# Attention row sums on one Trainium2 core: one more tile of a unit goes into the running sum by an accumulating transfer

## The chip, the cores and the metric

The kernel runs on one core of one Trainium2 chip. The metric is the device time of one execution in microseconds (us). A core has these engines, each with its own instruction stream, kept in step by semaphores: TensorE (PE; PEld is its weight load), VectorE (DVE), ScalarE (ACT), GpSimd (POOL) and SyncE (SP). DMA transfers are issued by SyncE and by GpSimd, and run on 16 DMA engines that all issuers share.

## The reference, cut to what matters

Two layers over x of shape (4, 56, 56, 256), float32. The change lies in the first, where every image is attention over its 3136 tokens with 8 heads of 32:

```python
qkv = jnp.einsum('bhwc,cd->bhwd', x, w_qkv)                  # x group-normed
attn = jnp.einsum('bnqd,bnkd->bnqk', q * scale, k * scale)
attn = jax.nn.softmax(attn, axis=-1)
out = jnp.einsum('bnqk,bnkd->bnqd', attn, v)
```

The softmax is computed as exp(score - 40) without a maximum, and the attention output is divided by the sum of these exponentials over all 3136 keys. The row sums are that sum.

## The kernel before, in words

Part A (to about 300 us) makes q, k and v and stores them in DRAM. Part B is the attention, about 300 to 2760 us. Part C is the second layer.

**Units and tiles.** Part B works in 56 units (UNITS). A unit is one image, one group of four heads and one chunk of 448 queries; 7 chunks make a group, two groups an image. A unit has 25 key tiles (NK), numbered kt = 0 to 24: 24 of 128 keys, and the last, kt = 24, of 64 keys. The program is unrolled; tile number n = 25 u + kt runs through all units without a break.

**What a tile does.** TensorE computes the scores of the four heads (`score_tile`, L1211, 12 matmuls). ScalarE takes the exponential in two instructions, head 0 alone and then heads 1 to 3 (`exp`, L1414), and writes the result to `prob[:, n % RING]`, a ring of RING = 8 slots. Two tiles later TensorE multiplies the slot with the values (`weighted_values`, L1221). VectorE adds the slot to one of two running sums (`add_probs`): `total` takes even tiles, `other` odd ones. The first additions take two tiles at once (kt = 1: tiles 0 and 1 into `total`, kt = 3: tiles 2 and 3 into `other`, L1266), each later one takes one tile (kt = 4 to 23, L1270). So VectorE has 22 additions a unit (ADDS = NK - 3), each of 128 x 1792 elements.

**The last tile.** Tile 24 is not added by VectorE. GpSimd issues a DMA with accum_op add of 64 x 1792 elements from the ring slot into `total` (`merge_last_tile`, L1543). It waits for the exponentials of tile 24 and for VectorE's addition of tile 22, the last one into `total`.

**After a unit.** GpSimd issues a second accumulating DMA, `other` into `total`, 128 x 1792 (`merge_accumulators`, L1551), after VectorE's last addition and the landing of tile 24. Two units later TensorE sums `total` over the partitions (`merged_sums`, L1240), ScalarE copies the result (`copy_sums`, L1281), and the sums go to DRAM and back in another shape (L1555, L1557), are inverted by VectorE at kt = 9 (L1480), go out and come back broadcast (L1562, L1567) and scale the output of the unit at kt = 17.

**GpSimd's order in a unit u**, one issue after another, each behind its own waits: tile 24 of unit u - 1 (L1543); sums of u - 2 to DRAM and back (L1555, L1557); `other` into `total` of u - 1 (L1551); inverses of u - 2 (L1562, and four of L1567).

**What frees a ring slot.** Before ScalarE writes tile n it waits for the matmuls that read tile n - 8, and for whatever adds tile n - 8: VectorE's addition, or for tile 24 the landing of its transfer (`last_merged`). As n - 8 = tile 24 for kt = 7 of the next unit, ScalarE's tile 7 waits for that landing.

**SyncE** loads queries for each unit, and at the first unit of each group (l = 0 and l = NC = 7 of an image) all keys and values for the group after it, 10 key and 5 value transfers (`load_k`, L1164 and L1166).

A second path, `exact()`, runs only where the scores could overflow. It is not taken here.

Of the kernel before, what the change touches and what calls it, by code (L numbers as in the profile page):

```python
# [36 lines left out]
ALU = mybir.AluOpType  # L37
# [15 lines left out]
NK = (T + P - 1) // P  # L53
# [79 lines left out]
START = 1  # L133
# [941 lines left out]
def part_b(nc, ctx, k, B, d, after):  # L1075
# [7 lines left out]

    ADDS = NK - 3
    SINGLE = 6
# [12 lines left out]
    with ExitStack() as banks:  # L1098
# [23 lines left out]
    inverted, scaled = sem("inverted", "DVE"), sem("scaled", "DVE")  # L1122
    last_merged, merged, sums_stored, sums_loaded, inv_stored, inv_loaded = [ctx.enter_context(nc.semaphore("b_" + name)) for name in (
        "last_merged", "merged", "sums_stored", "sums_loaded", "inv_stored", "inv_loaded")]
    att_stored = [sem(f"att_stored{s}") for s in range(2)]
# [117 lines left out]

    def row_sums(pe, u, in_total, in_other, side, ring):

        pe.wait_ge(added, START + ADDS * (u + 2))
        pe.wait_ge(exps, START + 2 * NK * (u + 2))
        sum_ps = scores[:, 3 * side, 0:CW]
        for a, kept in enumerate((total[:, in_total], other[:, in_other])):
            for h in range(HG):  # L1250
                nc.tensor.matmul(sum_ps[h * HD:(h + 1) * HD], k["ones"][:], kept[:, h, :],
                                 start=a == 0, stop=False)
        for h in range(HG):
            last = nc.tensor.matmul(sum_ps[h * HD:(h + 1) * HD], k["ones_last"][:], prob[:, ring, h, :],
                                    start=False, stop=True)
        last.then_inc(summed, 1)

    def add_probs(dve, u, in_total, in_other, kt, ring):

        if kt in (0, 2, NK - 1):  # L1260
            return
        a = kt // 2 if kt < 4 else kt % 2
        out = other[:, in_other] if a else total[:, in_total]
        dve.wait_ge(exps, START + 2 * (NK * (u + 1) + kt + 1))
        if kt < 4:
            nc.vector.tensor_tensor(out, prob[:, ring(kt - 1)], prob[:, ring(kt)], ALU.add).then_inc(added, 1)  # L1266
        else:

            dve.wait_ge(added, START + ADDS * (u + 1) + added_with(kt) - 2 + (kt == 5))
            nc.vector.tensor_tensor(out, out, prob[:, ring(kt)], ALU.add).then_inc(added, 1)  # L1270
# [36 lines left out]
    with nc.Block() as block:  # L1307
# [16 lines left out]
        def _(pe):  # L1324
# [5 lines left out]
            def fast():  # L1330
# [37 lines left out]
                u = UNITS - 1  # L1368
                row_sums(pe, u, u % 3, u % 2, 0, (NK * UNITS - 1) % RING)

            def exact():
                def unit(b, g, u, slot, use):
# [17 lines left out]
                    weighted_values(pe, u, g, NK - 1, (NK - 1) % RING)  # L1390
                    row_sums(pe, u, slot, slot, 1, (NK - 1) % RING)

# [12 lines left out]
        def _(act):  # L1405
# [5 lines left out]
            def fast():  # L1411
# [6 lines left out]
                for n in range(NK * UNITS):  # L1418
                    u, kt = divmod(n, NK)
                    act.wait_ge(scored, START + n + 1)  # L1420
                    if n >= RING:
                        v, j = divmod(n - RING, NK)
                        act.wait_ge(pv_done, START + NK + n - RING + 1)
                        if j == NK - 1:
                            act.wait_ge(last_merged, 16 * (v + 1))
                        else:
                            act.wait_ge(added, START + ADDS * (v + 1) + added_with(j))
# [34 lines left out]
        def _(dve):  # L1462
# [5 lines left out]
            def fast():  # L1468
                dve.sem_inc(added, ADDS)
                for u in range(UNITS):  # L1470
                    for kt in range(NK):
                        if kt == 1 and u > 2:
                            dve.wait_ge(summed, START + 1 + u - 2)
                        if kt == 3 and u > 1:
                            dve.wait_ge(merged, 16 * (u - 1))
                        add_probs(dve, u, u % 3, u % 2, kt, lambda j: (NK * u + j) % RING)
                        v = unit_at(u, kt, INVERT_AT, LATE_INVERT)
# [10 lines left out]
            def exact():  # L1488
                def unit(b, g, u, slot, use):
# [17 lines left out]
                    for kt in range(NK + 2):  # L1507
                        if kt < NK:
                            m = keys(kt)
                            dve.wait_ge(scored, START + 2 * NK * u + NK + kt + 1)  # L1510
                            if kt >= RING:
                                dve.wait_ge(pv_done, START + NK * (u + 1) + kt - RING + 1)
                                dve.wait_ge(added, START + ADDS * (u + 1) + added_with(kt - RING))
                            for hs, of in sides(kt):
                                v.tensor_tensor(prob[0:m, kt % RING, hs, :], scores[0:m, of, 0:CW],
                                                all_max[0:m, hs, :], ALU.subtract).then_inc(shifted, 1)
                        if kt >= 2:
                            add_probs(dve, u, slot, slot, kt - 2, lambda j: j % RING)
                    copy_out(dve, v.tensor_copy, u, slot, use)
                    copy_sums(dve, v.tensor_copy, u, 1)  # L1520
                    invert_all(dve, u, slot)

                dve.sem_inc(added, ADDS)
                with dve.Fori(0, B) as i:
# [8 lines left out]
        def _(pool):  # L1533
# [5 lines left out]
            def fast():  # L1539
                def merge_last_tile(u):  # L1540
                    pool.wait_ge(exps, START + 2 * NK * (u + 2))
                    pool.wait_ge(added, START + ADDS * (u + 1) + added_with(NK - 3))
                    pool.dma_start(total[0:KLAST, u % 3], prob[0:KLAST, (NK * (u + 1) - 1) % RING], accum_op=ALU.add) \  # L1543
                        .then_inc(last_merged, 16)

                def merge_accumulators(u):
                    pool.wait_ge(added, START + ADDS * (u + 2))
                    pool.wait_ge(last_merged, 16 * (u + 1))
                    if u:
                        pool.wait_ge(merged, 16 * u)  # L1550
                    pool.dma_start(total[:, u % 3], other[:, u % 2], accum_op=ALU.add).then_inc(merged, 16)  # L1551
# [18 lines left out]
                for u in range(1, UNITS):  # L1570
                    merge_last_tile(u - 1)
                    if u > 1:
# [68 lines left out]
```

## Time and profile before

| | us |
|---|---|
| median of 3 runs | 3064.75 (3059.82 to 3066.3) |
| the profiled execution | 3060.22 |
| its span, first to last instruction | 3058.5 |

The profiled execution is 4.5 us under the median. What follows is read from it: the page gives busy time per engine over the whole span; views of a stretch give it for a stretch; the view of waits tells which engine waited for which; the timelines give every instruction's start. An instruction's length is longer than the distance to the next start where two overlap, as they do on VectorE and ScalarE here, so rates are read from start to start.

### The profile page before, as it was taken

The numbers are of one execution on the slowest core, as the hardware profiler recorded it, in microseconds if no ns is written. First come the engines' busy times: TensorE is split into PE (matmuls) and PEld (weight loads), VectorE is DVE, ScalarE is ACT, GpSimd is POOL, SyncE is SP. The second block draws the span as 40 slices with busy tenths as digits, with TensorE's granted clock in tenths as the row PEclk, the third lists the DMA queues.
The fourth block names the chain that finished last, engine by engine and source line by source line (L and its number), as shares of the span: only waits on it lengthen the run. The fifth ranks groups of instructions, "written<-read, shape, count | busy, mean of one in ns | idle before, by whom it ended". The sixth has DMA issues, their size and how long they took to land.

```text
span 3058.5 us, 76763 instructions
## 1 busy us (share of the span) xinstructions
PE 2970.7 (97%) x32412; PEld 1391.3 (45%) x32412; DVE 2784.4 (91%) x2002; ACT 2716.8 (89%) x3444; POOL 438.7 (14%) x589
## 2 busy tenths in 40 slices
PE   7998999999999999999999999999999999996999
PEld 6887333333333333333333333333333333335887
DVE  5764899999999999999999999999999999996554
ACT  5655999999999999999999999999999999992444
POOL 2222011111111111111111111111111111123220
PEclk9999999999999999999999999999999999997999
DMA  8887432243224322432243224322432224324432
GB/s 304 305 304 298 146 56 48 52 123 59 50 50 123 59 50 51 122 59 50 50 123 59 50 56 117 59 52 49 123 59 54 51 54 101 56 42 145 150 115 73
DMA packets 144444, 302.01 MB, mean 99 GB/s; under 512 B 19732, under 2 KB 116464, under 8 KB 143088
## 3 DMA queue, kind: packets, MB, share of 16 engines
q1 hardware_dynamic: 119472, 207.72, 19.9%
q0 software_dynamic: 24640, 89.53, 17.7%
q8 instruction: 250, 4.10, 0.5%
q14 instruction: 82, 0.67, 0.1%
HBM read 117.67 MB, written 103.81 MB: 72 GB/s over the span
## 4 chain that ended last, share of the span: by engine, by line
ACT 58%; issue 18%; PE 11%; DMA 1%; DVE 1%; POOL 1%; SPq 0%; ACTq 0%; DVEq 0%; POOLq 0%
ACT b_prob L1414 57%; PE c_bank L262 2%; PE c_bank L264 2%; PE c_bank L263 2%; PE b_scores L1240 2%; DMA b_total<-b_prob 1%; PE c_bank L875 1%; PE c_bank L831 1%; PE b_scores L1211 1%; PE b_out L1221 1%; PE c_bank L863 0%; DVE b_total L1270 0%; DVE b_other L1270 0%; POOL c_att_low L976 0%; ACT b_sums L1281 0%
## 5 line engine op out<-in xcount | busy, mean ns | idle before, releaser
L1414 ACT ACTIVATE b_prob<-b_scores 128x448 f32<-128x448 f32 (+1 forms) x2800 | 2378.9, 919 | 20.8 <-PE b_scores L1211 16.8
L1221 PE MATMUL b_out<-b_prob,b_v_st 128*32 128x448 f32 x11200 | 1342.6, 551 | 0.8 <-ACT b_att L1276 0.6
L1211 PE MATMUL b_scores<-b_q_st,b_k_st 32*128 32x448 f32 x16800 | 1235.8, 395 | 15.3 <-DMA b_k_st<-k_scratch 11.1
L1211 PEld LDWEIGHTS b_scores<-b_q_st,b_k_st 32*128 32x128 f32 x16800 | 694.5, 183 | 1055.6 <-ACT b_prob L1414 930.0
L1270 DVE TENSOR_TENSOR b_other<-b_other,b_prob 128x1792 f32<-128x1792 f32 x560 | 1132.1, 2022 | 5.9
L1270 DVE TENSOR_TENSOR b_total<-b_total,b_prob 128x1792 f32<-128x1792 f32 x560 | 1129.7, 2017 | 0.4 <-ACT b_prob L1414 0.4
L1221 PEld LDWEIGHTS b_out<-b_prob,b_v_st 128*32 128x32 f32 x11200 | 227.6, 108 | 439.5 <-issue 429.4
L1543 POOL DMA_DIRECT2D b_total<-b_prob x55 | 46.7, 849 | 1219.7 <-ACT b_prob L1414 1200.8
L931 ACT ACTIVATE c_fg<-c_bank,c_bias_fg 32x448 f32<-32x448 f32 x56 | 35.1, 626 | 122.0 <-PE c_bank L264 121.3
L1567 POOL DMA_DIRECT2D b_inv<-inv_scratch x220 | 109.8, 504 | 118.6 <-DMA inv_scratch<-b_inv_few 111.5
L598 DVE SCALAR_TENSOR_TENSOR a_parts<-a_bank,a_parts 128x448 fp32r<-128x448 f32 x112 | 69.8, 624 | 62.4 <-ACT a_parts L495 62.4
L1266 DVE TENSOR_TENSOR b_total<-b_prob 128x1792 f32<-128x1792 f32 x56 | 113.0, 2019 | 14.7 <-ACT b_prob L1414 14.7
L1266 DVE TENSOR_TENSOR b_other<-b_prob 128x1792 f32<-128x1792 f32 x56 | 113.5, 2026 | 7.6 <-ACT b_prob L1414 7.5
L1562 POOL DMA_DIRECT2D inv_scratch<-b_inv_few x55 | 31.1, 566 | 475.8 <-DVE b_inv_few L1480 475.8
L262 PE MATMUL a_bank<-a_xn_high,a_w_high 128*128 128x448 f32 x224 | 86.3, 385 | 10.1 <-POOL a_xn_low L538 9.8
L1031 DVE TENSOR_TENSOR c_yn_low<-c_yn,c_yn_high 128x896 fp32r<-128x896 f32 x28 | 30.6, 1093 | 69.8 <-ACT c_yn_high L925 69.8
L495 ACT ACTIVATE a_parts<-a_bank 128x448 fp32r<-128x448 f32 x112 | 61.0, 545 | 28.4 <-PE a_bank L264 21.8
L264 PE MATMUL a_bank<-a_xn_high,a_w_low 128*128 128x448 f32 x224 | 82.5, 368 | 0.0
L263 PE MATMUL a_bank<-a_xn_low,a_w_high 128*128 128x448 f32 x224 | 82.5, 368 | 0.0
L976 POOL TENSOR_TENSOR c_att_low<-c_att,c_att_high 128x896 fp32r<-128x896 f32 x28 | 60.1, 2150 | 145.4 <-ACT c_att_high L920 145.3
L1557 POOL DMA_DIRECT2D b_inv_few<-sums_scratch x55 | 31.5, 572 | 315.8 <-DMA sums_scratch<-b_sums 315.8
L538 POOL TENSOR_TENSOR a_xn_low<-a_xn,a_xn_high 128x896 fp32r<-128x896 f32 x28 | 59.3, 2120 | 76.5 <-ACT a_xn_high L476 76.5
(143 smaller groups left out, 2022.4 us busy)
## 6 DMA issues: line engine op xcount, KB each, us to landing
b_total<-b_other POOLq DMA_DIRECT2D x55, 896.0 KB, 6.9
q_scratch<-a_parts SPq DMA_DIRECT2D x56, 448.0 KB, 7.2
k_scratch<-a_parts SPq DMA_DIRECT2D x56, 448.0 KB, 7.1
b_q_st<-q_scratch SPq DMA_DIRECT2D x56, 448.0 KB, 3.4
b_total<-b_prob POOLq DMA_DIRECT2D x55, 448.0 KB, 6.5
a_x_in<-in_x SPq DMA_DIRECT2D x28, 448.0 KB, 7.3
xT_scratch<-a_xT SPq DMA_DIRECT2D x4, 3136.0 KB, 10.2
att_scratch<-b_att SPq DMA_DIRECT2D x56, 224.0 KB, 1.9
```

What stands on the lines that cost most here:

```text
L262: nc.tensor.matmul(out, lh, rh, start=first, stop=False)
L263: nc.tensor.matmul(out, lh, rl, start=False, stop=False)
L264: return nc.tensor.matmul(out, ll, rh, start=False, stop=last)
L495: nc.scalar.activation(parts[:, n, 0, :], bank_q[i % 3][:, 0:CW], ACT.Copy, scale=SCALE) \
L598: v.scalar_tensor_tensor(out=parts[:, n, 1, :], in0=bank_q[i % 3][:, 0:CW], scalar=SCALE, in1=parts[:, n, 0, :].bitcast(F32), op0=ALU.mult ...
L1211: last = nc.tensor.matmul(scores[:, bank_of(side, h), 0:CW], k_st[g][ks][rows, cols], q_st[rows, slot, qs, :], start=n == 0, stop=n == len ...
L1221: last = nc.tensor.matmul(out_ps[h * HD:(h + 1) * HD, 0:CW], v_st[g][:, kt, h * HD:(h + 1) * HD], prob[:, ring, h, :], start=kt == 0, stop ...
L1240: last = nc.tensor.matmul(sum_ps[h * HD:(h + 1) * HD], k["ones"][:], total[:, u % 3, h, :], start=True, stop=True)
L1266: nc.vector.tensor_tensor(out, prob[:, ring(kt - 1)], prob[:, ring(kt)], ALU.add).then_inc(added, 1)
L1270: nc.vector.tensor_tensor(out, out, prob[:, ring(kt)], ALU.add).then_inc(added, 1)
L1414: nc.scalar.activation(prob[0:m, n % RING, to, :], scores[0:m, of, 0:CW], ACT.Exp, bias=-SHIFT) \
L1567: pool.dma_start(inv[h * HD:(h + 1) * HD, :], d["inv"][u, h:h + 1].broadcast_to([HD, CW])) \
```

## The change

The last full tile, kt = 23, is no longer added to `other` by VectorE but by a third accumulating DMA of GpSimd's queue, 128 x 1792 elements, `prob` slot into `other`. GpSimd issues it ahead of the transfer of tile 24, after the exponentials of tile 23 and VectorE's addition of tile 21 (the last one into `other`). A new semaphore, `tile_merged`, is raised by its landing. ScalarE's tile 6 of the next unit, which writes the same ring slot, waits for it, and so does `merge_accumulators`. VectorE's additions a unit fall from 22 to 21. The last unit keeps VectorE's addition. `exact()` keeps its 22.

```diff
-    ADDS = NK - 3
+    BY_DMA = NK - 2
+    ADDS, EXACT_ADDS = NK - 4, NK - 3
...
                         if j == NK - 1:
                             act.wait_ge(last_merged, 16 * (v + 1))
+                        elif j == BY_DMA:
+                            act.wait_ge(tile_merged, 16 * (v + 1))
                         else:
                             act.wait_ge(added, START + ADDS * (v + 1) + added_with(j))
...
-                        add_probs(dve, u, u % 3, u % 2, kt, lambda j: (NK * u + j) % RING)
+                        if kt != BY_DMA or u == UNITS - 1:
+                            add_probs(dve, u, u % 3, u % 2, kt, lambda j: (NK * u + j) % RING, ADDS)
...
-                def merge_last_tile(u):
+                def merge_last_tiles(u):
+                    pool.wait_ge(exps, START + 2 * (NK * (u + 1) + BY_DMA + 1))
+                    pool.wait_ge(added, START + ADDS * (u + 1) + added_with(BY_DMA - 2))
+                    pool.dma_start(other[:, u % 2], prob[:, (NK * u + BY_DMA) % RING], accum_op=ALU.add) \
+                        .then_inc(tile_merged, 16)
                     pool.wait_ge(exps, START + 2 * NK * (u + 2))
-                    pool.wait_ge(added, START + ADDS * (u + 1) + added_with(NK - 3))
+                    pool.wait_ge(added, START + ADDS * (u + 2))
                     pool.dma_start(total[0:KLAST, u % 3], prob[0:KLAST, (NK * (u + 1) - 1) % RING], accum_op=ALU.add) \
                         .then_inc(last_merged, 16)
...
                 def merge_accumulators(u):
-                    pool.wait_ge(added, START + ADDS * (u + 2))
+                    pool.wait_ge(tile_merged, 16 * (u + 1))
                     pool.wait_ge(last_merged, 16 * (u + 1))
```

The order of GpSimd's issues for one unit in the middle of part B, before (the names are destination<-source, the brackets the semaphores waited on):

```order
L1543 DMA b_total<-b_prob 64x1792 [waits b_added,b_exps]
L1555 DMA sums_scratch<-b_sums 4x448 [waits b_sum_copied]
L1557 DMA b_inv_few<-sums_scratch 128x14 [waits b_sums_stored]
L1551 DMA b_total<-b_other 128x1792 [waits b_merged,b_last_merged,b_added]
L1562 DMA inv_scratch<-b_inv_few 128x14 [waits b_inverted]
```

and in the changed kernel:

```order
L1547 DMA b_other<-b_prob 128x1792 [waits b_added,b_exps]
L1551 DMA b_total<-b_prob 64x1792 [waits b_added,b_exps]
L1563 DMA sums_scratch<-b_sums 4x448 [waits b_sum_copied]
L1565 DMA b_inv_few<-sums_scratch 128x14 [waits b_sums_stored]
L1559 DMA b_total<-b_other 128x1792 [waits b_merged,b_last_merged,b_tile_merged]
L1570 DMA inv_scratch<-b_inv_few 128x14 [waits b_inverted]
```

One more transfer stands at the head of the group, and the merge waits for its landing in place of VectorE.

VectorE at the edge between two units, before (the last three additions of one unit and the first two of the next):

```order
L1270 TENSOR_TENSOR b_other<-b_other,b_prob 128x1792 [waits b_added,b_exps]
L1270 TENSOR_TENSOR b_total<-b_total,b_prob 128x1792 [waits b_added,b_exps]
L1270 TENSOR_TENSOR b_other<-b_other,b_prob 128x1792 [waits b_added,b_exps]
L1266 TENSOR_TENSOR b_total<-b_prob 128x1792 [waits b_exps,b_summed]
L1266 TENSOR_TENSOR b_other<-b_prob 128x1792 [waits b_exps,b_merged]
```

and in the changed kernel:

```order
L1271 TENSOR_TENSOR b_other<-b_other,b_prob 128x1792 [waits b_added,b_exps]
L1271 TENSOR_TENSOR b_total<-b_total,b_prob 128x1792 [waits b_added,b_exps]
L1267 TENSOR_TENSOR b_total<-b_prob 128x1792 [waits b_exps,b_summed]
L1267 TENSOR_TENSOR b_other<-b_prob 128x1792 [waits b_exps,b_merged]
```

The addition of tile 23 into `other` is gone, so tile 22 is now followed by tile 1 of the next unit. On VectorE 55 additions go in all; ScalarE and TensorE keep their instructions and their order.

## Rows read from the trace of the kernel before

**Rows 1.** Page: busy time and share of the span by engine.

```profile
PE 2970.7 (97%) x32412; PEld 1391.3 (45%) x32412; DVE 2784.4 (91%) x2002; ACT 2716.8 (89%) x3444; POOL 438.7 (14%) x589
```

**Rows 2.** A stretch of the attention stage: core, us, engines' busy time, PEclk, DMA share, GB/s.

```profile
1600.00:2000.00 400.00, 398.79 (x4684) 152.61 (x4676) 399.06 (x222) 397.63 (x479) 49.09 (x81) 1.00 0.31 66
```

**Rows 3.** Waits 400:2700: who waited for whom, us in total, times, longest.

```profile
PEld b_scores L1211 <- ACT b_prob L1414: 877.8, 1195, 2.0
...
ACT b_prob L1414 <- DMA b_total<-b_prob: 3.9, 5, 1.4
DVE b_other L1266 <- ACT b_prob L1414: 3.7, 5, 1.1
```

**Rows 4.** Timeline of ACT, an ordinary unit's first tiles: start, length, instruction.

```profile
1445.52 0.53 ACT L1281 COPY b_sums<-b_scores 128x448 f32<-128x448 f32 x1 [0.27 <-PE b_scores L1240]
1445.95 9.62 ACT L1414 ACTIVATE b_prob<-b_scores 128x1344 f32<-128x1344 f32 x11
```

**Rows 5.** Timeline of DVE, the same unit's edge.

```profile
1443.09 2.02 DVE L1270 TENSOR_TENSOR b_total<-b_total,b_prob 128x1792 f32<-128x1792 f32 x1
1445.02 2.02 DVE L1270 TENSOR_TENSOR b_other<-b_other,b_prob 128x1792 f32<-128x1792 f32 x1
1446.96 2.02 DVE L1266 TENSOR_TENSOR b_total<-b_prob 128x1792 f32<-128x1792 f32 x1
1448.97 2.03 DVE L1266 TENSOR_TENSOR b_other<-b_prob 128x1792 f32<-128x1792 f32 x1
1450.91 2.02 DVE L1270 TENSOR_TENSOR b_total<-b_total,b_prob 128x1792 f32<-128x1792 f32 x1
```

**Rows 6.** Timeline of POOL there: transfers as GpSimd issues them.

```profile
1445.68 0.84 POOL L1543 DMA_DIRECT2D b_total<-b_prob  x1 [20.20 <-ACT b_prob L1414]
1446.34 0.75 POOL L1555 DMA_DIRECT2D sums_scratch<-b_sums  x1
1452.66 0.57 POOL L1557 DMA_DIRECT2D b_inv_few<-sums_scratch  x1 [5.57 <-DMA sums_scratch<-b_sums]
1453.22 0.92 POOL L1551 DMA_DIRECT2D b_total<-b_other  x1
```

**Rows 7.** Issue to landing, us, min/median/max: L1551's 55 transfers, then L1543's.

```profile
DMA to landing us min/median/max: 6.2/6.9/12.1
...
DMA to landing us min/median/max: 6.4/6.5/9.2
```

**Rows 8.** Stretches in which the two transfers of Rows 6 stream.

```profile
1447.00:1451.00 4.00, 4.00 (x48) 1.38 (x48) 4.00 (x4) 4.00 (x7) 0.09 (x1) 1.00 1.14 115
1455.00:1459.00 4.00, 4.00 (x56) 1.57 (x52) 4.00 (x4) 4.00 (x6) 0.00 (x0) 1.00 0.98 199
```

**Rows 9.** Timeline of ACT where a group's keys are loaded.

```profile
1541.91 28.75 ACT L1414 ACTIVATE b_prob<-b_scores 128x448 f32<-128x448 f32 x34 [1.09 <-DMA b_total<-b_prob]
```

**Rows 10.** DMA issues of two such stretches; SyncE's first key load of the first.

```profile
b_total<-b_other POOLq DMA_DIRECT2D x1, 896.0 KB, 11.4
...
b_total<-b_prob POOLq DMA_DIRECT2D x1, 448.0 KB, 9.2
...
b_total<-b_prob POOLq DMA_DIRECT2D x1, 448.0 KB, 7.8
...
1530.56 0.81 SPq L1164 DMA_DIRECT2D b_k_st<-k_scratch  x2
```

**Rows 11.** Timeline of PE at part B's start, then its clock there and late.

```profile
309.46 1.49 PE L1211 MATMUL b_scores<-b_q_st,b_k_st 32*128 32x448 f32 x12 [0.65 <-ACT b_prob L1414]
...
312.54 1.49 PE L1211 MATMUL b_scores<-b_q_st,b_k_st 32*128 32x448 f32 x12
...
310.00:312.00 2.00, 2.00 (x20) 0.54 (x12) 1.38 (x1) 1.59 (x3) 0.00 (x0) 0.50 1.03 410
318.00:320.00 2.00, 2.00 (x28) 0.81 (x28) 1.70 (x1) 2.00 (x4) 0.00 (x0) 1.00 1.07 411
2755.00:2760.00 5.00, 1.47 (x8) 0.40 (x12) 3.75 (x3) 0.00 (x0) 4.09 (x5) 0.62 0.14 49
```

More of the change, by code:

```diff
@@ L1122, in part_b @@
     inverted, scaled = sem("inverted", "DVE"), sem("scaled", "DVE")
-    last_merged, merged, sums_stored, sums_loaded, inv_stored, inv_loaded = [ctx.enter_context(nc.semaphore("b_" + name)) for name in (
-        "last_merged", "merged", "sums_stored", "sums_loaded", "inv_stored", "inv_loaded")]
+    tile_merged, last_merged, merged, sums_stored, sums_loaded, inv_stored, inv_loaded = [ctx.enter_context(nc.semaphore("b_" + name)) for name in (
+        "tile_merged", "last_merged", "merged", "sums_stored", "sums_loaded", "inv_stored", "inv_loaded")]
     att_stored = [sem(f"att_stored{s}") for s in range(2)]
@@ L1242, in merged_sums, with row_sums @@
         last.then_inc(summed, 1)
-    def row_sums(pe, u, in_total, in_other, side, ring):
-        pe.wait_ge(added, START + ADDS * (u + 2))
+    def row_sums(pe, u, in_total, in_other, side, ring, all_added):
+        pe.wait_ge(added, START + all_added)
         pe.wait_ge(exps, START + 2 * NK * (u + 2))
@@ L1256, in row_sums, with add_probs @@
         last.then_inc(summed, 1)
-    def add_probs(dve, u, in_total, in_other, kt, ring):
+    def add_probs(dve, u, in_total, in_other, kt, ring, adds):
         if kt in (0, 2, NK - 1):
@@ L1267, in add_probs @@
         else:
-            dve.wait_ge(added, START + ADDS * (u + 1) + added_with(kt) - 2 + (kt == 5))
+            dve.wait_ge(added, START + adds * (u + 1) + added_with(kt) - 2 + (kt == 5))
             nc.vector.tensor_tensor(out, out, prob[:, ring(kt)], ALU.add).then_inc(added, 1)
@@ L1368, in fast @@
                 u = UNITS - 1
-                row_sums(pe, u, u % 3, u % 2, 0, (NK * UNITS - 1) % RING)
+                row_sums(pe, u, u % 3, u % 2, 0, (NK * UNITS - 1) % RING, ADDS * (u + 2) + 1)
             def exact():
@@ L1390, in unit @@
                     weighted_values(pe, u, g, NK - 1, (NK - 1) % RING)
-                    row_sums(pe, u, slot, slot, 1, (NK - 1) % RING)
+                    row_sums(pe, u, slot, slot, 1, (NK - 1) % RING, EXACT_ADDS * (u + 2))
                 pe.sem_inc(pv_done, NK)
@@ L1512, in unit @@
                                 dve.wait_ge(pv_done, START + NK * (u + 1) + kt - RING + 1)
-                                dve.wait_ge(added, START + ADDS * (u + 1) + added_with(kt - RING))
+                                dve.wait_ge(added, START + EXACT_ADDS * (u + 1) + added_with(kt - RING))
                             for hs, of in sides(kt):
@@ L1517, in unit @@
                         if kt >= 2:
-                            add_probs(dve, u, slot, slot, kt - 2, lambda j: j % RING)
+                            add_probs(dve, u, slot, slot, kt - 2, lambda j: j % RING, EXACT_ADDS)
                     copy_out(dve, v.tensor_copy, u, slot, use)
@@ L1521, in unit @@
                     invert_all(dve, u, slot)
-                dve.sem_inc(added, ADDS)
+                dve.sem_inc(added, EXACT_ADDS)
                 with dve.Fori(0, B) as i:
@@ L1570, in fast @@
                 for u in range(1, UNITS):
-                    merge_last_tile(u - 1)
+                    merge_last_tiles(u - 1)
                     if u > 1:
```

## The prediction

> **What bounds the kernel now.** I read the page's busy line first [rows 1], then one stretch of the attention stage [rows 2], then its waits [rows 3]. The page has TensorE at 97% and VectorE at 91%, which tells nothing of who sets the pace: inside part B TensorE, VectorE and ScalarE are all busy over 99% of 400 us [rows 2]. The waits decide it. TensorE's weight loads of the scores wait for ScalarE in 1195 tiles, 877.8 us in sum; ScalarE waits for nothing but a transfer, 3.9 us in five places; VectorE waits for ScalarE for 3.7 us at tile 3 (L1266) [rows 3]. So ScalarE sets the pace, and VectorE only just keeps up.
>
> The timelines show how close. On ScalarE the 11 instructions from tile 2's second one to tile 7's end take 9.62 us [rows 4], and 1.70 us is one tile. On VectorE an addition takes 1.93 to 1.94 us from start to start [rows 5], more than a tile, so VectorE falls behind as a unit goes on and catches up at the edge, where 2 additions serve 4 tiles and tile 24 costs it nothing. ScalarE finishes tile 3 near 1448.9, and VectorE begins it at 1448.97 [rows 4, 5]: it has caught up there in every unit, and waited for the tile a little. ScalarE is never held by VectorE.
>
> The other chain at the edge is the transfer of tile 24. GpSimd issues it at 1445.68, as VectorE has ended tile 22 (begun 1443.09, 2.02 long) plus 0.57 us [rows 5, 6]. ScalarE's tile 7 needs its landing. Where keys are loaded the landing took 9.2 us and ScalarE stood 1.09 us [rows 9, 10], so tile 7 needs it 9.2 - 1.09 = 8.1 us after the issue. It mostly takes 6.5 [rows 7], so the spare is 1.6 us a unit. That spare is what this change draws on.
>
> **The VectorE addition removed.** 55 x 1.93 = 106 us of VectorE's work go [rows 5]. None of it is on the path: tile 1 of the next unit starts at about 1445.0 instead of 1446.96, but tile 3 still waits for ScalarE at 1448.9 [rows 4, 5]. From tile 3 on the chain of additions is the same. I cost this at nothing gained, and VectorE stands about 2 us a unit, just before tile 3.
>
> **The added transfer, in an ordinary unit.** It can be issued when VectorE ends tile 21, one addition before the old issue, so 1.93 us ahead of it [rows 5, 6]. Tile 24's transfer can't move forward: it still needs tile 22. Both go into GpSimd's one queue. That this queue serves in turn is seen in the 7 KB store of the sums: issued at 1446.34, right behind tile 24, its landing is what lets the next issue go at 1452.66 [rows 6], 6.3 us later, as late as the 448 KB ahead of it.
> First tile 23 for ScalarE's tile 6: that one comes 1.70 us before tile 7, so it needs the landing 8.1 - 1.7 = 6.4 us after the old issue. The nearest transfer, `other` into `total`, has the same 128 x 1792 elements and lands after 6.9 us, 6.2 at best [rows 7]. 6.9 - 1.93 = 5.0, so 1.4 us are to spare: no stall of its own.
> Then tile 24 behind it. 448 KB stream from about 1447.0 at 115 GB/s, 458.8 / 115 = 4.0 us; 896 KB at 199 GB/s take 917.5 / 199 = 4.6 us [rows 8]. (The 64-row transfer is slower a byte.) From issue to first packet 1447.0 - 1445.68 = 1.3 us, and 6.5 - 1.3 - 4.0 = 1.2 us from there to the landing. Both in a row land tile 24 at 1.3 + 4.6 + 4.0 + 1.2 = 11.1 us after the new first issue, 11.1 - 1.9 = 9.2 after the old issue. Needed at 8.1: ScalarE's tile 7 is **X = 1.1 us late**. Bounds: with the best landing (6.2 - 2.5 = 3.7 us of stream) X = 0.2; with the median landing and all of 6.5 - 1.3 behind it, 6.9 + 5.2 - 1.9 - 8.1 = 2.1.
>
> **How often that counts.** VectorE's chain starts at tile 3, and the stall comes at tile 7, where VectorE is about 1.3 us behind ScalarE (tile 4 begins at 1450.91; three more additions, one of them longer by 0.2, bring tile 7 to 1456.9, ScalarE ended it at 1455.57) [rows 4, 5]. A stall up to 1.3 us does not delay the additions, so neither the next issues. But it moves the next unit's tile 7 back. The next unit's stall is then X less the one before: the stalls alternate, X and 0, or share X, and cost X for two units.
>
> **The six edges where keys are loaded.** The first load goes out at 1530.56 [rows 10], about when tile 23's transfer would (1532.64 - 1.93 = 1530.7). There tile 24 landed 7.8 to 9.2 us after issue [rows 10], about 8.5 over the six, 2.0 more than 6.5; `other` into `total`, issued later in the loads, took up to 12.1 against 6.9, 5.2 more [rows 7]. I take 2.0 for tile 24 again and 1.3 for tile 23, a quarter of the 5.2, since its stream meets the loads at their start: X' = 1.1 + 2.0 + 1.3 = **4.4 us**. Bounds 1.1 + 2.0 = 3.1 and 3.1 + 5.2 = 8.3. A stall this long holds VectorE too, by 4.4 - 1.3, and the unit after has none: X - 4.4 + 3.1 is under 0.
>
> **The sum.** 55 units have both transfers behind them, 6 of them with loads. Six ordinary units before the first such edge give 3 X. Between edges lie 6 ordinary units, the first with no stall, so 3 X, less X at the edge that follows them, five times: 10 X. Thirteen at the end give 6 X. 19 x 1.1 = 21 us; 6 x 4.4 = 26 us; the stalls there now at these edges, about 2.5 of the 3.9 us [rows 3], are in it already. 21 + 26 - 2.5 = +44.5. On the profiled 3060.2 that is 3105, on the median 3064.75 it is **3109 us**. With both bounds: 4 + 19 - 2.5 = +20, so 3085, and 40 + 50 - 2.5 = +87, so 3152.
>
> **Waits behind it.** The sums' store comes behind both transfers, so the inverse's load and the merge go about 9.2 - 6.5 = 2.7 us later. The load was issued at 1452.66 [rows 6], and VectorE comes to tile 9, where it needs it, near 1456.9 + 2 x 1.94 = 1460.8, 8.1 us later; 2.7 less still leaves 5.4. The merge is wanted a unit later. I cost both at nothing; if at the loaded edges that cover is gone, the inverse holds VectorE, which is held by then anyway.
>
> **A page against this.** By `dma_us = 2.0 + bytes / 436e3` (the Trainium skill, DMA: Bandwidth & Descriptors, "Anatomy of one DMA — SWDGE (gpsimd) path") the two transfers would take 4.1 and 3.1 us alone, and in a row, as an estimate, 2.0 + 2.1 + 1.1 = 5.2 us, which would leave no stall at all and the sum at 0. The trace doesn't agree, with 6.9 and 6.5 for accumulating ones [rows 7].
>
> **The rivals.**
> (1) *The transfer is hidden.* If the streams overlap so that the two together take under 8.1 + 1.9 = 10.0 us instead of 11.1, ordinary units have no stall. The 64-row stream leaves something unused (115 against 199 GB/s) [rows 8], which speaks for it; each DMA engine is busy all through both, which speaks against. With 6 edges at about 1 us more: 3060 to 3070, no change.
> (2) *Faster.* VectorE's absence for 2 us of a unit's 43.5 (25 tiles of 1.70 us and two copies) relieves ScalarE's writes. If ScalarE's tile got 2% quicker in these, 0.04 us a unit would be 2 us; only if VectorE were the true pace could it be more, at most some 0.25 us a unit, the time that ScalarE stands for TensorE's sums [rows 4], 14 us: 3051. It decides from where ScalarE waits for VectorE; it nowhere does [rows 3].
> (3) *The clock.* At a loaded edge TensorE stands with ScalarE for about 4 us. The trace has no standstill this long in the run of units; late, where TensorE was busy 1.47 of 5 us, the granted clock fell to 0.62 [rows 11]. At half clock (1.2 GHz) TensorE is the bound: 3.08 us from one tile's scores to the next [rows 11], 1.38 over 1.70. Low for 5 to 20 us costs 2.2 to 9 us, six times 13 to 54: 3122 to 3163. "TensorE: Matmul & The Clock Gate" (the Trainium skill, Part 1) has the array fall to 1.2 GHz after it idled.
> (4) *No alternation.* Should each ordinary stall delay the next issue too, 49 x 1.1 + 26 - 2.5 = +77: 3142.
>
> **Chances.** Forecast 63%, (1) 12%, (2) 4%, (3) 13%, (4) 8%. A measurement can tell about 0.2%, 6 us, from no change. Faster 4%, same 12%, slower 84%. The range leaves out (1) and (2) and the far end of (3): 3078 to 3155.
>
> **What would show it.** In the profile after: ScalarE's waits on b_total<-b_prob total 45 to 50 us, at tile 7, in about every second unit by 1 us and by 3 to 6 at six edges; tile 24's landing near 9 us from its issue (it was 6.5); nearly none on b_other<-b_prob; VectorE idle about 110 us, at L1267, for ScalarE; ScalarE's 1.70 us a tile unchanged; TensorE's clock 1.00. Wrong if landings stay under 8 us (rival 1), if stalls come every unit (4), or if the clock falls at the edges (3).

## The result, and the profile after

| | before | after |
|---|---|---|
| median of 4 runs, us | 3064.14 (3059.82 to 3066.3) | 3089.69 (3087.12 to 3091.29) |
| ratio to before, 95% interval | | 1.0094 (1.0082 to 1.0106) |
| the profiled execution, us | 3060.22 | 3089.02 |
| its span, us | 3058.5 | 3087.2 |

The change makes the kernel 25.6 us slower by the medians, and about 29 us (25 to 32) by the ratio. The two profiled executions differ by 28.7 us in span, and that is the difference the rows below are about.

The busy line of the page answers to [rows 1], and the same stretch of the attention stage to [rows 2]:

```profile
PE 2970.4 (96%) x32412; PEld 1387.7 (45%) x32412; DVE 2682.7 (87%) x1947; ACT 2712.2 (88%) x3444; POOL 489.2 (16%) x644
...
1600.00:2000.00 400.00, 394.08 (x4620) 150.69 (x4620) 377.06 (x210) 391.71 (x473) 57.20 (x90) 1.00 0.42 87
```

VectorE's busy time fell by 101.7 us (2784.4 to 2682.7), about the 106 us of its 55 additions. TensorE and ScalarE have the same work as before, to 5 us. In the stretch VectorE is now busy 377 of 400 us in place of 399, and the other two have lost 5 to 6 us of 400 as well: they stand.

The waits of 400:2700, as in [rows 3] (us in total, times, longest):

```profile
DVE b_other L1267 <- ACT b_prob L1415: 118.5, 53, 2.5
...
ACT b_prob L1415 <- DMA b_total<-b_prob: 25.0, 23, 3.4
...
ACT b_prob L1415 <- PE b_out L1222: 7.9, 9, 0.9
...
DVE b_other L1271 <- ACT b_prob L1415: 5.9, 7, 2.3
...
ACT b_prob L1415 <- PE b_scores L1212: 2.5, 3, 1.4
ACT b_prob L1415 <- DMA b_other<-b_prob: 1.8, 4, 1.1
```

ScalarE waited 3.9 us for a transfer before. Now it is 25.0 us in 23 places for tile 24's. The 7.9 us in 9 places under L1222 stand at the same tile 7 and are the same wait: TensorE's work named there was long done, and ScalarE starts 0.1 us after tile 24's landing in each of them (in one unit issued at 443.98, landed at 453.0, ScalarE's start at 453.11). The 1.8 us are tile 6 waiting for tile 23's transfer. VectorE waits for ScalarE 118.5 us before tile 3's addition, where it waited 3.7: the work it lost became idle time there.

A pair of ordinary units on ScalarE (start, length, instruction, idle before it), and TensorE at the first stall, show the stall and its absence:

```profile
1426.19 33.86 ACT L1415 ACTIVATE b_prob<-b_scores 128x448 f32<-128x448 f32 x40 [0.81 <-DMA b_total<-b_prob]
...
1461.62 41.92 ACT L1415 ACTIVATE b_prob<-b_scores 128x1344 f32<-128x1344 f32 x49
...
1513.82 6.67 ACT L1415 ACTIVATE b_prob<-b_scores 128x448 f32<-128x448 f32 x8 [0.81 <-DMA b_total<-b_prob]
...
1426.79 0.88 PE L1212 MATMUL b_scores<-b_q_st,b_k_st 32*128 32x448 f32 x12 [0.62 <-ACT b_prob L1415]
```

ScalarE stood 0.81 us before tile 7 of one unit (1426.19). The 49 instructions from 1461.62 run through the next unit's tile 7 without a gap, and at 1513.82 the unit after stands 0.81 us again. From stall to stall it is 87.63 us. Two units of before are 2 x 43.48 = 86.96 (the issues of tile 24 at 1445.68 in [rows 6] and at 1532.64 are 86.96 apart, two units). So a gap of ScalarE shown as 0.81 costs 0.67; about 0.14 of each is not lost. From about 2260 us on the stalls are shared instead (0.54, 0.37, 0.53 and 0.65 us in four units in a row).

The 0.14 tells who sets the pace, and it isn't ScalarE, as the prediction had it. In the middle of a unit of the kernel before, TensorE's matmuls and then one exponential of ScalarE:

```profile
1473.31 0.88 PE L1211 MATMUL b_scores<-b_q_st,b_k_st 32*128 32x448 f32 x12
1474.12 0.96 PE L1221 MATMUL b_out<-b_prob,b_v_st 128*32 128x448 f32 x8
1475.01 0.88 PE L1211 MATMUL b_scores<-b_q_st,b_k_st 32*128 32x448 f32 x12
...
1474.24 0.55 ACT L1414 ACTIVATE b_prob<-b_scores 128x448 f32<-128x448 f32 x1
```

TensorE goes from scores to values to the next scores without a gap, 1.70 us a tile (1473.31 to 1475.01); in a whole ordinary unit it stands 0.13 us. It does not wait for ScalarE in between: the scores at 1475.01 start 0.22 us after head 0's exponential, which frees their bank, has ended (1474.24 + 0.55), but at the stall above, where TensorE did wait, 0.06 after it (1426.73 to 1426.79). ScalarE begins a tile 0.05 us after its scores end (1473.31 + 0.88 = 1474.19, then 1474.24). After the stall the scores were ready, and there ScalarE's next two tiles came 1.62 and 1.60 us apart. So TensorE's 1.70 is the pace, and ScalarE has a little to spare. The 877.8 us of [rows 3] are the weight loads' waits, which overlap matmuls still running, and not waits of the matmuls. What a stall of ScalarE costs is by how much it makes TensorE late: TensorE stood 0.62 us before 1426.79.

The transfers' times from issue to landing, min/median/max, tile 23's (L1547) and then tile 24's (L1551), to hold against [rows 7]:

```profile
DMA to landing us min/median/max: 6.3/6.5/9.4
...
DMA to landing us min/median/max: 8.8/9.0/11.7
```

Tile 24's went from 6.5 to 9.0 us, and tile 7 needs it at 8.1.

The first edge with key loads is the worst one. On ScalarE, then on TensorE, then the stretches with TensorE's clock (PEclk is the third number from the end):

```profile
631.32 1.73 ACT L1415 ACTIVATE b_prob<-b_scores 128x448 f32<-128x448 f32 x2 [3.44 <-DMA b_total<-b_prob]
633.46 1.73 ACT L1415 ACTIVATE b_prob<-b_scores 128x448 f32<-128x448 f32 x2 [0.41 <-PE b_scores L1212]
636.53 1.73 ACT L1415 ACTIVATE b_prob<-b_scores 128x448 f32<-128x448 f32 x2 [1.35 <-PE b_scores L1212]
638.99 28.93 ACT L1415 ACTIVATE b_prob<-b_scores 128x448 f32<-128x448 f32 x34 [0.73 <-PE b_scores L1212]
...
631.91 1.49 PE L1212 MATMUL b_scores<-b_q_st,b_k_st 32*128 32x448 f32 x12 [3.41 <-ACT b_prob L1415]
...
634.99 1.49 PE L1212 MATMUL b_scores<-b_q_st,b_k_st 32*128 32x448 f32 x12
...
626.00:632.00 6.00, 2.59 (x32) 0.74 (x24) 4.69 (x3) 2.42 (x4) 0.14 (x1) 0.93 0.97 218
632.00:639.00 7.00, 7.00 (x56) 2.62 (x60) 4.76 (x3) 4.50 (x6) 1.34 (x2) 0.57 1.03 330
```

ScalarE stood 3.44 us, TensorE 3.41, and then the granted clock was 0.57 on average over 7 us: most of that time at the lower of its two levels, 1.2 GHz (0.50), the rest at 2.4 GHz (1.00). Scores took 1.49 us in place of 0.88, and ScalarE waited another 0.41 + 1.35 + 0.73 = 2.5 us for them. At the other five edges ScalarE stood 1.5 to 2.2 us and TensorE 1.3 to 2.0, and the clock stayed.

**The sum of it.** ScalarE's stalls in the whole span are 26.8 + 7.9 + 1.8 = 36.5 us on transfers, in 39 places, and 2.5 for the clock; less 3.9 before, less 39 x 0.14 = 5.5: 29.6 us, against 28.7 measured. The stalls at tiles 6 and 7, and the fall of the clock behind one of them, account for the whole change.

### The profile page after: what moved, and what is told of

Read it like the earlier page. It is cut to its first block, busy times and chain, and to the rows that moved or that the text cites. A ratio compares the mean times of both kernels' runs of the same rounds, so it can differ in the third digit from the quotient of the medians.

```text
span 3087.2 us, 76763 instructions
## 1 busy us (share of the span) xinstructions
PE 2970.4 (96%) x32412; PEld 1387.7 (45%) x32412; DVE 2682.7 (87%) x1947; ACT 2712.2 (88%) x3444; POOL 489.2 (16%) x644
## 3 DMA queue, kind: packets, MB, share of 16 engines
q0 software_dynamic: 32560, 139.99, 25.6%
## 4 chain that ended last, share of the span: by engine, by line
ACT 41%; issue 22%; PE 15%; DMA 7%; DVE 5%; POOL 1%; ACTq 0%; SPq 0%; DVEq 0%; POOLq 0%
ACT b_prob L1415 40%; DMA b_total<-b_prob 6%; DVE b_total L1271 4%; PE b_out L1222 3%; PE b_scores L1212 3%; PE c_bank L262 2%; PE c_bank L264 2%; PE c_bank L263 2%; DVE b_other L1271 1%; PE b_scores L1241 1%; PE c_bank L875 1%; PE c_bank L831 1%; PE c_bank L863 0%; DMA b_other<-b_prob 0%; POOL c_att_low L976 0%
## 5 line engine op out<-in xcount | busy, mean ns | idle before, releaser
L1415 ACT ACTIVATE b_prob<-b_scores 128x448 f32<-128x448 f32 (+1 forms) x2800 | 2374.4, 919 | 55.6 <-DMA b_total<-b_prob 26.8
L1222 PE MATMUL b_out<-b_prob,b_v_st 128*32 128x448 f32 x11200 | 1343.4, 551 | 0.8 <-ACT b_att L1277 0.7
L1271 DVE TENSOR_TENSOR b_total<-b_total,b_prob 128x1792 f32<-128x1792 f32 x560 | 1129.0, 2016 | 0.4 <-ACT b_prob L1415 0.3
L1271 DVE TENSOR_TENSOR b_other<-b_other,b_prob 128x1792 f32<-128x1792 f32 x505 | 1022.4, 2025 | 11.7 <-ACT b_prob L1415 5.9
L1222 PEld LDWEIGHTS b_out<-b_prob,b_v_st 128*32 128x32 f32 x11200 | 227.6, 108 | 437.7 <-issue 427.6
L1547 POOL DMA_DIRECT2D b_other<-b_prob x55 | 49.4, 898 | 1107.5 <-ACT b_prob L1415 957.9
```

Of the source, the lines that this page charges most:

```text
L1222: last = nc.tensor.matmul(out_ps[h * HD:(h + 1) * HD, 0:CW], v_st[g][:, kt, h * HD:(h + 1) * HD], prob[:, ring, h, :], start=kt == 0, stop ...
L1415: nc.scalar.activation(prob[0:m, n % RING, to, :], scores[0:m, of, 0:CW], ACT.Exp, bias=-SHIFT) \
```

## The experiments

All ran beside the kernel before on the same chip. Its median was 3060.3 us beside the first four, 3061.0 beside the next four, 3060.8 beside the last two; ratios are to these.

**The removal alone.** Nothing adds tile 23:

```diff
                         elif j == BY_DMA:
-                            act.wait_ge(tile_merged, 16 * (v + 1))
+                            act.wait_ge(added, START + ADDS * (v + 1) + added_with(j - 1))
...
-                    pool.dma_start(other[:, u % 2], prob[:, (NK * u + BY_DMA) % RING], accum_op=ALU.add) \
-                        .then_inc(tile_merged, 16)
```

> One part alone: VectorE's addition of tile 23 is gone in 55 units and nothing takes its place, so tile 23 is left out of those row sums. My theory (the new transfer delays tile 24's, and that alone costs): 3060 to 3066 us, like the kernel before; ScalarE waits 2 to 4 us in all on b_total<-b_prob; VectorE idle some 2 us a unit at L1267. Rival A (the shorter VectorE chain or its idle time itself costs): 3080 to 3090. Rival B (less VectorE work does speed ScalarE, and the change hid it): under 3055.

Measured 3061.6 us, ratio 1.0004 (0.9995 to 1.0014). VectorE at the unit's edge:

```profile
1442.98 2.01 DVE L1271 TENSOR_TENSOR b_total<-b_total,b_prob 128x1792 f32<-128x1792 f32 x1
1444.91 2.01 DVE L1267 TENSOR_TENSOR b_total<-b_prob 128x1792 f32<-128x1792 f32 x1
1448.87 2.03 DVE L1267 TENSOR_TENSOR b_other<-b_prob 128x1792 f32<-128x1792 f32 x1 [1.94 <-ACT b_prob L1415]
```

Tile 1's addition starts right after tile 22's, 2 us earlier than in [rows 5], and tile 3's where it did: it waits 1.94 us for ScalarE. 106 us of VectorE's work are worth nothing, and taking them away does no harm either. Rivals A and B fall. The row sums of this version leave tile 23 out.

**The transfer alone.** VectorE keeps all 22 additions, and a copy of the transfer goes into a spare buffer:

```diff
+                    pool.wait_ge(exps, START + 2 * (NK * (u + 1) + NK - 1))
+                    pool.wait_ge(added, START + ADDS * (u + 1) + added_with(NK - 4))
+                    if u:
+                        pool.wait_ge(tile_merged, 16 * u)
+                    pool.dma_start(all_max[:], prob[:, (NK * u + NK - 2) % RING], accum_op=ALU.add) \
+                        .then_inc(tile_merged, 16)
```

> The other part alone: the kernel before with all 22 additions on VectorE, plus a transfer of tile 23's slot, same size, same place in GpSimd's queue and the same wait of ScalarE's tile 6, accumulating into a buffer nobody reads. My theory: as the changed kernel, 3085 to 3095 us, tile 24's landing 9.0 us from issue, stalls at tile 7 in every second unit of about 0.9. Rival A (it was VectorE's missing work): 3062 to 3068. Rival C (DMA traffic slows the engines evenly): slower than before without stalls at tile 7.

Measured 3093.2 us, ratio 1.0111 (1.0094 to 1.0128). Tile 24's landing, and ScalarE's waits in 400:2720:

```profile
DMA to landing us min/median/max: 8.9/9.1/11.3
...
ACT b_prob L1414 <- DMA b_total<-b_prob: 27.6, 28, 3.2
...
ACT b_prob L1414 <- PE b_out L1221: 7.0, 8, 0.9
```

The whole loss is there, with the stalls of the changed kernel; the two ratios (1.0111 and 1.0094) don't differ clearly. The transfer costs, and VectorE's relief gives nothing back that shows.

**Half the bytes.** Only heads 0 and 1 of tile 23 are transferred:

```diff
-                    pool.dma_start(other[:, u % 2], prob[:, (NK * u + BY_DMA) % RING], accum_op=ALU.add) \
+                    pool.dma_start(other[:, u % 2, 0:2], prob[:, (NK * u + BY_DMA) % RING, 0:2], accum_op=ALU.add) \
```

> One size changed: the transfer of tile 23 carries heads 0 and 1 only (128 x 896), so the row sums of heads 2 and 3 lack tile 23. My theory (time in the one queue): its stream is about 2.2 us in place of 4.5, tile 24 lands near 9.0 - 2.2 = 6.8 us after issue, under the 8.1 needed; no stall in ordinary units, 0 to 1 us at the six edges with key loads: 3061 to 3069. Rival C (number of transfers or their fixed cost counts, not bytes): landing stays over 8.1, 3080 or more.

Measured 3067.6 us, ratio 1.0026 (1.0017 to 1.0036). The issues (KB each, median us to landing), then the waits:

```profile
b_other<-b_prob POOLq DMA_DIRECT2D x55, 448.0 KB, 4.2
b_total<-b_prob POOLq DMA_DIRECT2D x55, 448.0 KB, 6.9
...
ACT b_prob L1415 <- DMA b_total<-b_prob: 7.6, 6, 1.9
```

Tile 24 lands at 6.9 where 6.8 was expected, and all six stalls (1.0 to 1.9 us, where I had expected up to 1) stand at the edges with loads. So it is the time of the stream in the queue, and not the number of transfers. The stalls are not all of the 7 to 8 us: of the 7.7 by which this profiled execution is longer than the one before, 3.5 lie in part B, and the rest mainly in part A (4.5 us), which the edit doesn't touch. The row sums of heads 2 and 3 leave tile 23 out.

**A longer queue.** A third transfer between the two:

```diff
+                    pool.dma_start(all_max[:, 0:2], prob[:, (NK * u + BY_DMA) % RING, 0:2], accum_op=ALU.add) \
+                        .then_inc(tile_merged, 16)
...
-                            act.wait_ge(tile_merged, 16 * (v + 1))
+                            act.wait_ge(tile_merged, 32 * (v + 1))
```

> One cost enlarged: the changed kernel with a third transfer between the two, half of tile 23's slot (128 x 896, about 2.2 us of stream) accumulated into a buffer nobody reads. X, the lateness of tile 24 in ordinary units, goes from 0.9 to about 3.1 us. My theory (a stall moves the next unit's need back, but only as long as it is under the 1.3 us by which VectorE trails ScalarE at tile 7; a longer one delays the additions too): about X - 1.3 = 1.8 us in every unit, 55 x 1.8 = 99 us and some 2 us more at each of the six edges: 3060 + 110 = 3170, 3155 to 3185. Half of X each unit without that limit: 3060 + 85 + 12 = 3157 or less. No sharing at all: 3060 + 170 = 3230 or more.

Measured 3196.6 us, ratio 1.0436 (1.0413 to 1.0459): 136 us, over my 95 to 125. ScalarE in two early units and two late ones, then TensorE and its clock in the first of them, tile 24's landing, and two waits:

```profile
553.39 3.35 ACT L1415 ACTIVATE b_prob<-b_scores 128x448 f32<-128x448 f32 x4 [2.09 <-DMA b_total<-b_prob]
557.83 1.73 ACT L1415 ACTIVATE b_prob<-b_scores 128x448 f32<-128x448 f32 x2 [1.09 <-PE b_scores L1212]
559.86 28.92 ACT L1415 ACTIVATE b_prob<-b_scores 128x448 f32<-128x448 f32 x34 [0.30 <-PE b_scores L1212]
...
599.25 33.86 ACT L1415 ACTIVATE b_prob<-b_scores 128x448 f32<-128x448 f32 x40 [0.98 <-DMA b_total<-b_prob]
...
2164.49 33.87 ACT L1415 ACTIVATE b_prob<-b_scores 128x448 f32<-128x448 f32 x40 [1.18 <-DMA b_total<-b_prob]
...
2210.00 5.49 ACT L1415 ACTIVATE b_prob<-b_scores 128x448 f32<-128x448 f32 x7 [1.17 <-DMA b_total<-b_prob]
...
553.99 0.88 PE L1212 MATMUL b_scores<-b_q_st,b_k_st 32*128 32x448 f32 x12 [1.88 <-ACT b_prob L1415]
...
556.28 1.49 PE L1212 MATMUL b_scores<-b_q_st,b_k_st 32*128 32x448 f32 x12
...
554.00:558.00 4.00, 4.00 (x36) 1.67 (x40) 3.27 (x3) 2.91 (x4) 1.48 (x2) 0.63 0.57 116
...
DMA to landing us min/median/max: 11.2/11.4/13.6
...
DVE b_other L1271 <- ACT b_prob L1415: 47.2, 52, 3.1
...
ACT b_prob L1415 <- PE b_scores L1212: 24.5, 28, 1.4
```

Tile 24 lands 11.4 us after its issue, so X is 11.4 - 8.1 = 3.3 us, and my rule gives 3.3 - 1.3 = 2.0 in every unit. The late units show just that: from tile 7 to tile 7 it is 2210.00 - 2164.49 = 45.51 us, 2.0 over 43.48. Each ordinary unit from 1940 to 2860 us takes 45.3 to 45.6, but for two that follow a longer stall (44.7 and 46.6) and the unit at part C's loads. Tile 6 stands there as well, for the added transfer (0.71 and 0.97 us in these two). Half of X each, the sharing without limit, would be 1.65, and no sharing 3.3. VectorE now waits for ScalarE 47.2 us in the middle of units (L1271), where it waited 5.9: that is the limit of 1.3 us at work.

The early units look like an alternation, 2.09 and then 0.98 us here (in most pairs 1.9 to 2.4 and 1.0 to 1.5), but it comes with the clock, which I left out. After TensorE had stood only 1.88 us the granted clock fell, to 0.63 on average in 554:558; the scores took 1.49 us, and ScalarE lost 1.09 + 0.30 us more. The unit behind such a fall has the small stall. Where the clock stayed, at 1060.88 (1.98 us) and at 1798.28 (1.96), the next unit stood 2.17 and 2.03 again. Such waits for scores are 24.5 us of the total, of the size of the miss (26 us over the 3170 that I had in the middle); the smaller stalls behind them give part of it back.

**Key loads away from the edge.** The next group's keys and values are loaded after tile 11:

```diff
-            load_k(b, 1)
             for l in range(U):
...
-                if l == NC:
+                if l in (0, NC):
+                    sp.wait_ge(scored, START + per_unit * u + 11)
                     sp.wait_ge(pv_done, START + NK * (u + 1))
-                    if more:
+                    if l == 0:
+                        load_k(b, 1)
+                    elif more:
                         load_k(b + 1, 0)
```

> The changed kernel with the key and value loads of the next group issued after tile 11 of the unit in place of its first tile, so that they meet neither transfer at the unit's edge. My theory: the seven places with loads turn into ordinary units; ScalarE's stalls there fall from 13 us in six to about 0.4 each, and the one fall of TensorE's clock (at 631 us, 2.5 us) goes: 3089.7 - 11 to 14, 3075 to 3080. Rival D (the edges cost for another reason, such as the new group's own first tiles): 3087 to 3092.

Measured 3078.6 us, ratio 1.0065 (1.0048 to 1.0082). ScalarE's waits in 400:2720:

```profile
ACT b_prob L1417 <- DMA b_total<-b_prob: 19.6, 33, 1.1
...
ACT b_prob L1417 <- PE b_out L1224: 8.1, 9, 1.0
...
ACT b_prob L1417 <- DMA b_other<-b_prob: 0.6, 1, 0.6
```

The longest is 1.1 us where it was 3.4. Of the 0.94% that the change costs, 0.29%, some 9 us (3 to 15 by the two intervals; 11 by the medians), were the loads' at the edges; 0.65%, 20 us, are left: 28.3 us of gaps shown in 43 places, less 0.14 each, are 22. The edges are not quite ordinary without the loads: at three of the six tile 24 still landed after 9.9 to 10.05 us (9.0 elsewhere), and ScalarE stood 1.0 to 1.1.

**Another tile.** Tile 22 by transfer, into `total` after tile 20; VectorE ends with 23 into `other`, and tile 24 goes there:

```diff
-    BY_DMA = NK - 2
+    BY_DMA = 22
...
+        if by_dma and kt > BY_DMA:
+            a = 1
...
-                    pool.dma_start(other[:, u % 2], prob[:, (NK * u + BY_DMA) % RING], accum_op=ALU.add) \
+                    pool.dma_start(total[:, u % 3], prob[:, (NK * u + BY_DMA) % RING], accum_op=ALU.add) \
...
-                    pool.dma_start(total[0:KLAST, u % 3], prob[0:KLAST, (NK * (u + 1) - 1) % RING], accum_op=ALU.add) \
+                    pool.dma_start(other[0:KLAST, u % 2], prob[0:KLAST, (NK * (u + 1) - 1) % RING], accum_op=ALU.add) \
```

> Another tile by transfer: tile 22 instead of 23, added to total and issued right after VectorE's addition of tile 20, some 3.9 us ahead of the old issue instead of 1.9; tile 23 stays with VectorE, and tile 24's transfer goes into other after it. VectorE has as little work as in the changed kernel, GpSimd's queue as many bytes. My theory (only the head start of the stream counts): tile 22 streams until about 2 us after the old issue, tile 24 lands near 7.2 us after its own, 0.7 us before tile 7 needs it; ordinary stalls gone, 1 to 1.5 us at the six edges with key loads: 3062 to 3070. Rival C (bytes in the queue or their contention cost, wherever they stand): 3085 to 3095.

Measured 3070.0 us, ratio 1.0030 (1.0019 to 1.0041). GpSimd's issues in one unit, and the landings of tile 24:

```profile
1442.71 0.90 POOL L1556 DMA_DIRECT2D b_total<-b_prob  x1 [17.05 <-ACT b_prob L1424]
1446.77 0.83 POOL L1560 DMA_DIRECT2D b_other<-b_prob  x1 [3.16 <-DVE b_other L1280]
...
DMA to landing us min/median/max: 6.6/6.9/9.4
```

The same bytes in the same queue, issued 4.06 us ahead, leave tile 24 at 6.9 us. No unit without other loads stalls. The six edges do, by 0.8 to 1.6 us, 6.8 in sum (one of them stands under the values' matmul, as above). One more stall, of 3.25 us at 2544.49, stands behind a landing of 11.8 us of tile 22's transfer, issued at 2532.55: SyncE had put out seven loads of part C between 2526.6 and 2530.2. TensorE's clock fell after it, and that unit took 48.14 us, 4.7 over 43.48. That the loads cause it is argued from their place, and no run moves them. Rival C, a loss of 3085 or more wherever the bytes stand, falls: in ordinary units they cost nothing. Contention with SyncE's loads does cost, and here it is about all that is left.

**The same with late key loads.** Both edits together:

> Tile 22 by transfer (the run that measured 3070.0) with the key and value loads after tile 11 of the unit. My theory: nothing is left of what the transfer costs, the five stalls of 0.8 to 1.6 us at the edges go, and it is back at the kernel before: 3060 to 3065, no faster, though VectorE has 106 us less to do. If something else of the transfer costs: 3067 to 3071.

Measured 3062.8 us, ratio 1.0010 (1.0000 to 1.0020). Back at the kernel before, within 0.2%: with the queue's time out of the way the change is worth nothing, either way. In the profiled execution it is so by balance. The edges stand 0.28 and 0.20 us at most, less than in the kernel before, and the stall beside part C's loads is there again (2.94 us, behind a landing of 11.5), in a unit 4.3 us over 43.48.

**Using what was freed.** In three runs VectorE also takes the copy of the row sums from ScalarE, ahead of tile 1's addition:

```diff
+                        if kt == 1 and u > 1:
+                            if u > 2:
+                                dve.wait_ge(sums_stored, 16 * (u - 2))
+                            copy_sums(dve, nc.vector.tensor_copy, u - 2, (NK * u + SUMS_AT + 1) % 2)
```

> A version meant to beat both: tile 22 by transfer as in the run before, and the copy of the row sums out of PSUM (0.86 us of every unit on ScalarE with its wait, 0.43 a start to start) taken by VectorE ahead of tile 1's addition, in the time that the transfer set free. My theory: ScalarE sets the pace, so 53 x 0.86 = 46 us go; tile 7 comes 0.86 us earlier, so tile 24's landing leaves no spare and a stall of 0.1 to 0.3 a unit and 2 at the edges comes back, 15 to 25 us: 3030 to 3040. Rival E (VectorE, with the copy, or TensorE waiting for it, becomes the bound): 3045 to 3065.

> The run before with the key and value loads after tile 11 of the unit. My theory: the edges' stalls, about 2 us at six places and their clock risk, go: 10 to 14 us under the run before. Rival D (VectorE or TensorE is the bound there): within 5 us of it.

> The changed kernel (tile 23 by transfer) with the copy of the row sums on VectorE. My theory, a test of how stalls share out: ScalarE's unit is 0.86 us shorter, so tile 24 is 0.86 us later against tile 7: 0.9 + 0.86 = 1.8 for two units, 0.9 a unit in place of 0.45. Half of the 46 us saved is given back: 3089.7 - 46 + 23, 3062 to 3072. Without the sharing (rival: every unit stalls in full) all of it would be given back: 3085 to 3095.

Measured 3075.7 us with tile 22 (1.0048, 1.0031 to 1.0064), 3071.8 with late keys on top (1.0031, 1.0020 to 1.0043), 3091.8 on the changed kernel (1.0101, 1.0084 to 1.0118). None saves anything; all three of my forecasts of a gain were wrong, the first and the third by 36 and 20 us over their ranges. The third lies in the range of its rival, 3085 to 3095, but not for the rival's reason: its stalls still come mostly in every second unit, and there is no saving to give back. The first's edge of a unit on ScalarE, TensorE and VectorE, and its waits:

```profile
1453.36 0.54 ACT L1286 COPY b_att<-b_out 128x448 f32<-128x448 f32 x1
...
1496.97 0.54 ACT L1286 COPY b_att<-b_out 128x448 f32<-128x448 f32 x1
...
1499.88 40.83 ACT L1424 ACTIVATE b_prob<-b_scores 128x448 f32<-128x448 f32 x48 [0.74 <-PE b_scores L1212]
...
1497.14 0.96 PE L1241 MATMUL b_scores<-b_total,ones 128*32 128x448 f32 x8
...
1498.94 0.88 PE L1212 MATMUL b_scores<-b_q_st,b_k_st 32*128 32x448 f32 x12
...
1498.26 0.62 DVE L1291 COPY b_sums<-b_scores 128x448 f32<-128x448 f32 x1 [0.38 <-PE b_scores L1241]
...
ACT b_prob L1424 <- PE b_scores L1212: 39.1, 53, 1.1
```

ScalarE's copy is gone, but it now stands 0.74 us in every unit for the scores of tile 3. These go into the PSUM bank that holds the row sums, and TensorE starts them (1498.94) when the copy is out (1498.26 + 0.62). From the sums' matmul to the scores it is 1.80 us; the unit is 1496.97 - 1453.36 = 43.61 us, 0.13 longer than before. At this place of a unit the bank's chain of sums, copy and scores runs beside ScalarE and is as long as ScalarE's own work; ScalarE filled it with the copy. And TensorE, which sets the pace, stood only 0.13 us in a whole ordinary unit of the kernel before: nothing taken off ScalarE could win more than 55 x 0.13 = 7 us (an estimate from that trace). So the 0.86 us that I counted as ScalarE's to save were not on the path. The late key loads gave 3.8 us there, where I expected 10 to 14, as the edges of this version had 7.5 us of stalls to lose and not the 12 I took.

No version here is faster than the kernel before.

## Why the prediction came out as it did

Forecast 3109 us, +44.5; measured 3089.69, +25.6, slower as forecast, inside the range of 3078 to 3155, but 1.5 (by the ratio) to 1.7 times (by the medians) too much.

- **ScalarE sets the pace.** Wrong: TensorE does, at 1.70 us a tile without a gap, and ScalarE follows 0.05 us behind its scores. The prediction took the weight loads' waits for TensorE's. It did little harm to this forecast, as a stall of ScalarE passes on to TensorE but for 0.14 us; it is what made the forecasts of a gain from ScalarE's copy wrong.
- **VectorE's addition gives nothing.** Right, and shown by the removal alone (1.0004). VectorE's wait came where it was put, before tile 3 (118.5 us; 110 forecast).
- **Tile 24 lands behind tile 23.** Right: from 6.5 to 9.0 us (9.2 forecast) after its issue, and the transfer alone brings the whole loss. Tile 23 itself landed after 6.5, before its need in all but four units, and those stalls are 1.8 us.
- **X = 1.1 us.** Slightly over: 9.0 - 8.1 = 0.9. The gaps shown are 0.8 to 0.9.
- **The alternation.** Right: X and 0 in most units, shared in the late ones. Rival (4), the full stall in every unit, fell, and the longer queue shows the limit of 1.3 us.
- **X' = 4.4 us at the six edges.** This term was mis-sized most. Tile 24 landed there at 11.7, 10.9, 10.4, 10.7, 11.0 and 10.6 us, 2.8 late on average and not 4.4; the gaps are 3.6, 2.1, 1.7, 1.9, 2.2 and 1.5. I had added 1.3 us for tile 23 and, again, the 2.0 that tile 24's transfer loses beside loads in the kernel before. Tile 23's landed at 7.7 to 8.5, 1.45 over 6.5 on average, as taken; but tile 24 lost only 0.45 more. The likely reason, argued and not tested alone: its 2.0 was mostly a late start of its packets behind the loads, and with tile 23 ahead in the queue, issued with the first load, there is no start left to be late. The run with late key loads has the loads' part of it at some 9 us (3 to 15); by my X' - X it would have been 6 x 3.3 = 20.
- **The sum, again with these sizes:** 19 x 0.9 + 6 x 2.8 - 2.5 = 31 us, and 0.14 of each gap isn't lost, 39 x 0.14 = 5.5; with 2.5 for the clock, 28.4 against 28.7 in the profiled executions. The 0.14 per gap was a term I didn't have: it is the time that ScalarE had to spare against TensorE.
- **Rival (3), the clock,** came true at one edge of six, after TensorE had stood 3.41 us, for 2.5 us of ScalarE's time. I had 13 to 54 for six. By "TensorE: Matmul & The Clock Gate" (the Trainium skill, Part 1) the array falls to 1.2 GHz after it idled; the trace agrees at this edge; at the other five TensorE stood 1.3 to 2.0 us, and the clock stayed.
- **The rule against it,** 2.0 us plus bytes over 436 GB/s (the Trainium skill, DMA: Bandwidth & Descriptors), would have hidden both transfers. The runs differ: 6.5 us for 128 x 1792 where it has 4.1, and 9.0 for the one behind it.

## What to carry to other kernels

A transfer takes work from a busy engine only if its own queue has time where it is put: ask what stands behind it in that queue, when that is needed, and what the spare is, before counting the engine time saved. Here 1.6 us of spare at one place decided, and a transfer of the same size issued some 2 us earlier, for another tile, cost nothing in ordinary units. And find out who sets the pace from starts and ends, not from waits alone. Three engines were busy 99% of the time here; 106 us off one of them were worth nothing, since it was only keeping up, and the long waits in the list were those of weight loads behind matmuls that never stood.

## What the runs showed of the hardware that I had not expected

- **64 rows cost more than 128.** 448 KB accumulated over 128 partitions (half the columns) land after 4.2 us, 448 KB over 64 partitions after 6.5. The bytes are the same; 64 rows streamed at 115 GB/s, 128 at 199 [rows 8].
- **The clock can fall after a short stand.** TensorE's granted clock fell after stands of 3.41 us (after) and of 1.88 us (the longer queue), and not at the five edges where it stood up to 1.96 us (after). In the longer queue itself it also stayed after stands of 1.89 us (at 1798.87) and 2.15 us (at 921.89), so the length of the stand alone doesn't tell. One fall in an ordinary unit cost ScalarE about 1.4 us, the one behind 3.41 us 2.5.
- **A gap isn't all lost.** A stall of ScalarE shown as 0.81 us cost 0.67, since ScalarE, with its scores ready, does a tile in 1.60 to 1.62 us where TensorE takes 1.70, and so makes up some of it in the next two tiles.
- **An accumulating transfer beside VectorE did not slow it.** With 22 additions and the added transfer, an addition still took 2.02 us in the mean.
